# FFN weight tiles prepared three steps ahead instead of two, in a ring of six

## Chip, cores and metric

One core of a Trainium2 chip runs the whole kernel. The metric is the device time of one execution in microseconds (us); lower is better. The engines are PE (TensorE, matmul; PEld is its weight load), DVE (VectorE), ACT (ScalarE), POOL (GpSimd) and SP (SyncE, which issues DMAs here). Each has its own instruction queue and works through it in order; they meet through semaphores.

## What is computed

A transformer block with adaptive layer norms: an additive attention with running sums, and then a mixture of 16 experts, of which each token uses 6, plus a shared expert. There are two batches (B) of 512 tokens with 256 features.

```python
mod = silu(c) @ wmod                       # sa, ca, ga, sb, cb, gb: shifts, scales, gates
h = layernorm(x) * (1 + ca) + sa
x = x + ga * attention(h)
h = layernorm(x) * (1 + cb) + sb
x = x + gb * ffn(h)

def attention(h):                          # h goes through a second layernorm first
    q, k, v = h @ Wq.T + bq, h @ Wk.T + bk, h @ Wv.T + bv
    qw = exp((q @ Wqa.T + bqa) / 16);  qw = qw / cumsum(qw)
    mixed = cumsum(qw * q) * k
    kw = exp((mixed @ Wka.T + bka) / 16);  kw = kw / cumsum(kw)
    return cumsum(kw * mixed) * v

def ffn(x):                                # E = 16 experts of 176 rows, a shared one of 352
    combine = normalized top 6 of softmax(x @ gate_w.T)
    out = sum over e of combine[:, e] * ((silu(x @ g[e].T) * (x @ u[e].T)) @ w2[e].T)
    return out + shared expert, without a weight
```

## The kernel before

**Numbers in two halves.** Every large product is made from a high half (fp32r) and a low half (what the high half leaves over), in three passes: high by high, low weights by high data, high weights by low data (L386, L387, L395).

**The feed-forward part.** The rows of all experts and of the shared one are laid end to end and cut into 25 steps of 128 rows (STEPS), of which the first three hold the shared expert. Both batches go through all of them, so there are 50 steps: 0 to 24 for the first batch, 25 to 49 for the second. In step s PE makes the gate product (`up_g`, 6 matmuls of 512 columns), the up product (`up_u`, 6) and then the down product of step s - 3 (`down`, 6; the distance is LAG = 3). On the way from up to down, ACT does silu; DVE multiplies by the routing weight of each expert (L971, from rows broadcast by DMA into `cwide`) and by silu (L976); ACT makes the high half of the activation (`act_high`, L659) and DVE its low half (`act_low`, L983).

**A step's weight tile.** SP loads it by DMA (384 KB) into one of three `stage` buffers (STAGE); a load waits until POOL is through with the buffer's last tile (`wl_ready`). ACT copies it to the high half `wh` (`weight_high`, L587), and POOL subtracts that to get the low half `wl` (`weight_low`, L280). `wh` and `wl` are rings of six slots (RING), which are free again when the down product that read them has ended:

```python
act.wait_ge(tile_in[r % STAGE], ...)
if r >= RING:
    act.wait_ge(down_done, s - RING + 1)
act.activation(wh[:, r % RING, :], stage[:, r % STAGE, :], ACT.Copy).then_inc(wh_ready, 1)
```

LEAD = 2 says how many steps ahead of PE's step ACT and POOL do this. In step s, ACT's queue holds `act_high(s-1)`, `silu(s)`, whatever attention outputs are due, and `weight_high(s + LEAD)`, in this order; POOL's holds `weight_low(s + LEAD)` and what attention work is due behind it.

**The head and the mixed steps.** Before step 0 the first batch goes through the attention (up to about 78 us of the span). ACT copies the first LEAD tiles there, in front of `v0` (L681), and POOL makes `LEAD - 1` low halves between the mixing of the queries and the key products (L348) and one more behind them (L358). The second batch's attention, its third layer norm and its routing are woven into steps 0 to 25 of the first batch's feed-forward. PE takes a group of them behind the down product of a given step (SLOT): `ka0` in step 8, `ka1` in 9, the transposes `x0` and `x1` in 15 and 16, `n0` and `n1` in 19 and 20, the router in 21 and `cT` (the routing weights, transposed) in 25. DVE has its share of this between its products of steps 1 to 14 and 17 to 24 (`late`), and puts `act_low` of the step behind it. POOL takes the key products behind the tiles of steps 9 and 10, and `inverse_std(2, 1)`, which makes `rstd` for the third layer norm, behind the tile of step 18. ACT takes the router's exponential (`route_exp`) behind the copy of step 23.

**The loops.** From step 29 on for PE, DVE and ACT, and from 25 on for POOL, three turns of six steps run as a hardware loop; the rest is written out.

Of the kernel before, what the change touches and what calls it, by code (L numbers as in the profile page):

```python
# [49 lines left out]
RING = 6  # L50
STAGE = 3
CWIDE = 3
LEAD = 2
ROW_PRODUCTS = [(b, col) for b in range(B) for col in (D, 0)]
LAG = 3
PROJ = {"q": 0, "k": 1, "qa": 2, "v": 3, "ka": 4}
# [18 lines left out]
def adaln_block(nc, a):  # L75
    ctx = ExitStack()
    with ctx:
# [181 lines left out]
        def _(pool):  # L259
# [9 lines left out]
            def inverse_std(ln, b):  # L269

                t = slice(b * NT, (b + 1) * NT)
                pool.wait_ge(var_ready[ln], b + 1)
                mark(pool.tensor_scalar(var_eps[:, ln, t], mv[:, ln, t, 1], LN_EPS, None, ALU.add))
                settle()
                pool.tensor_tensor(rstd[:, ln, t], var_eps[:, ln, t], neg_half[:], ALU.pow).then_inc(rstd_ready[ln], 1)  # L275

            def weight_low(s, r):

                pool.wait_ge(wh_ready, s + 1)
                pool.tensor_tensor(wl[:, r % RING, :], stage[:, r % STAGE, 0:WCOLS],  # L280
                                   wh[:, r % RING, 0:WCOLS], ALU.subtract).then_inc(wl_ready, 1)
# [20 lines left out]
            def split_q(b, m):  # L302
                pool.wait_ge(group_out, NTH[b, f"q{m}"])
                pool.tensor_tensor(mxl[:, m, :], qkv[b][:, 0, m, :], mxh[:, m, :], ALU.subtract).then_inc(q_split, 1)
# [19 lines left out]
            def split_z(k):  # L324

                pool.wait_ge(group_out, NTH[1, f"z{k}"])
                pool.tensor_tensor(hl[1][:, k, :], hf[:, k, :], hh[1][:, k, :], ALU.subtract).then_inc(h2_split, 1)
# [19 lines left out]
            split_z(1)  # L347
            for s in range(LEAD - 1):  # L348
                weight_low(s, s)
# [6 lines left out]
            for m in range(KD):  # L356
                split_q(1, m)
            weight_low(LEAD - 1, LEAD - 1)  # L358
            inverse_std(2, 0)
            for m in range(KD):  # L360
                query_product(1, m)
            for s in range(STEPS):
                weight_low(s + LEAD, s + LEAD)
                for m in range(KD):
# [4 lines left out]
            first = STEPS  # L369
            n_loop = (2 * STEPS - LEAD - first) // RING * RING  # L370
            with pool.Fori(0, n_loop // RING) as turn:
                for r in range(first, first + RING):
                    weight_low(turn * RING + (r + LEAD), r + LEAD)
            for s in range(first + n_loop, 2 * STEPS - LEAD):
                weight_low(s + LEAD, s + LEAD)
# [755 lines left out]
```

## Time and profile before

| | |
|---|---|
| Median of 3 runs | 307.99 us (307.47 to 308.22) |
| The profiled execution | 308.18 us, span 306.4 us |
| PE busy | 274.7 us, 90% of the span |
| DVE busy | 213.2 us, 70% |
| ACT busy | 143.5 us, 47% |
| POOL busy | 143.1 us, 47% |
| Chain that ended last | PE 59%, DVE 24%, rest 17% |

The span runs from the first to the last instruction; all times inside the profile count from its start. Busy time is a mean over stages of different kinds: which engine sets the pace has to be read stage by stage. An engine that waits in its queue is idle in this count.

### The profile page before, as it was taken

How to read it: one execution, taken by the hardware profiler on the slowest of the kernel's cores; microseconds unless marked ns; L12 is line 12 of the kernel's file. 1: busy time of each engine (PE TensorE's matmuls, PEld its weight loads, DVE VectorE, ACT ScalarE, POOL GpSimd, SP SyncE). 2: the span in 40 equal slices, each digit the busy share in tenths (PEclk: the TensorE clock that was granted, in tenths of full speed). 3: DMA queues.
4: the chain of work that ended last, by engine and by line, in shares of the span. 5: the costliest groups of instructions: out<-in, count | busy, mean ns of one | idle time of the engine just before them, and what ended most of it. 6: DMA issues, size and time to landing. Idle time of an engine off the chain costs nothing.

```text
span 306.4 us, 3710 instructions
## 1 busy us (share of the span) xinstructions
PE 274.7 (90%) x1156; PEld 216.0 (70%) x1156; DVE 213.2 (70%) x349; ACT 143.5 (47%) x221; POOL 143.1 (47%) x99
## 2 busy tenths in 40 slices
PE   3868547969889899999999999999999999999995
PEld 2636434857768667788888788787888888888883
DVE  2999897996588998899857767626455454455452
ACT  4524623523552446974354467544544444544420
POOL 1492475797144445474536234443444443344400
PEclk9967957996999999999999999999999999999999
DMA  7940001001035444445455354347454555445101
GB/s 239 393 176 1 0 0 51 2 0 51 4 103 143 142 112 158 150 116 182 154 171 171 91 168 114 87 134 238 146 144 147 166 171 164 141 138 198 60 1 70
DMA packets 18352, 37.51 MB, mean 122 GB/s; under 512 B 2944, under 2 KB 4736, under 8 KB 18208
## 3 DMA queue, kind: packets, MB, share of 16 engines
q1 hardware_dynamic: 17424, 35.95, 37.5%
q10 hardware_dynamic: 912, 1.38, 1.3%
q8 instruction: 7, 0.11, 0.2%
q14 instruction: 9, 0.07, 0.1%
HBM read 36.20 MB, written 1.11 MB: 122 GB/s over the span
## 4 chain that ended last, share of the span: by engine, by line
PE 59%; DVE 24%; issue 4%; POOL 4%; ACT 3%; DMA 3%; SPq 0%; DVEq 0%; POOLq 0%; ACTq 0%
PE bank L386 19%; PE bank L395 19%; PE bank L387 19%; DVE xtok L785 3%; DVE run L859 2%; DVE stats L733 2%; DMA xtok<-in_x 2%; DVE run L810 1%; DVE xtok L772 1%; DVE act_l L983 1%; DMA cwide<-crows 1%; DVE bank L971 1%; DVE run L862 1%; PE bank L481 1%; DVE bank L976 1%
## 5 line engine op out<-in xcount | busy, mean ns | idle before, releaser
L280 POOL TENSOR_TENSOR wl<-stage,wh 128x768 fp32r<-128x768 f32 x50 | 95.4, 1909 | 117.9 <-ACT wh L587 117.9
L386 PE MATMUL bank<-hh,wh 128*128 128x512 f32 x200 | 80.2, 401 | 4.1 <-POOL wl L280 2.0
L387 PE MATMUL bank<-hh,wl 128*128 128x512 f32 x200 | 79.2, 396 | 0.0
L659 ACT ACTIVATE act_h<-bank 128x512 fp32r<-128x512 f32 x50 | 29.9, 598 | 84.3 <-DVE bank L976 77.6
L395 PE MATMUL bank<-hl,wh 128*128 128x512 f32 x200 | 62.9, 396 | 0.0
L971 DVE TENSOR_TENSOR bank<-bank,cwide 128x512 f32<-128x512 f32 x44 | 30.7, 697 | 36.8 <-PE bank L395 35.3
L983 DVE TENSOR_TENSOR act_l<-bank,act_h 128x512 fp32r<-128x512 f32 x50 | 34.2, 684 | 23.9 <-ACT act_h L659 23.8
L386 PEld LDWEIGHTS bank<-hh,wh 128*128 128x128 f32 x200 | 37.6, 188 | 14.8 <-POOL wl L280 3.3
L395 PEld LDWEIGHTS bank<-hl,wh 128*128 128x128 f32 x200 | 37.5, 188 | 9.0
L387 PEld LDWEIGHTS bank<-hh,wl 128*128 128x128 f32 x200 | 37.6, 188 | 8.3
L587 ACT ACTIVATE wh<-stage 128x768 fp32r<-128x768 f32 x50 | 41.9, 841 | 0.0
L976 DVE TENSOR_TENSOR bank<-sg,bank 128x512 f32<-128x512 f32 x50 | 34.8, 696 | 9.4 <-DVEq L973 3.9
L653 ACT ACTIVATE sg<-bank 128x512 f32<-128x512 f32 x50 | 29.8, 596 | 23.0 <-PE bank L395 22.7
L386 PE MATMUL bank<-act_h,wh 128*128 128x512 f32 x100 | 39.4, 394 | 0.0
L387 PE MATMUL bank<-act_h,wl 128*128 128x512 f32 x100 | 39.3, 393 | 0.0
L395 PE MATMUL bank<-act_l,wh 128*128 128x512 f32 x100 | 39.0, 390 | 0.0
L386 PEld LDWEIGHTS bank<-act_h,wh 128*128 128x128 f32 x100 | 18.8, 188 | 4.9 <-DVE xT L993 0.4
L395 PEld LDWEIGHTS bank<-act_l,wh 128*128 128x128 f32 x100 | 18.8, 188 | 4.3
L387 PEld LDWEIGHTS bank<-act_h,wl 128*128 128x128 f32 x100 | 18.8, 188 | 4.2
L785 DVE TENSOR_SCALAR xtok<-xtok,mv,rstd 128x256 f32<-128x256 f32 x16 | 11.8, 800 | 3.8 <-POOL rstd L275 3.8
L816 DVE RECIPROCAL run<-run 128x256 f32<-128x256 f32 x8 | 13.9, 1742 | 0.0
L287 POOL TENSOR_TENSOR qkv<-qkv,ew 128x512 f32<-128x512 f32 x8 | 11.3, 1421 | 5.0 <-ACT ew L622 4.9
(118 smaller groups left out, 315.2 us busy)
## 6 DMA issues: line engine op xcount, KB each, us to landing
stage<-in_tiles SPq DMA_DIRECT2D x50, 384.0 KB, 3.4
cwide<-crows SPq DMA_DIRECT2D x40, 128.0 KB, 3.5
cwide<-crows SPq DMA_DIRECT2D x8, 224.0 KB, 3.4
cwide<-crows SPq DMA_DIRECT2D x8, 192.0 KB, 3.6
qkv<-in_aw SPq DMA_DIRECT2D x5, 256.0 KB, 5.8
cwide<-crows SPq DMA_DIRECT2D x8, 160.0 KB, 3.4
xT<-in_xT SPq DMA_DIRECT2D x1, 1024.0 KB, 11.0
outT<-xT ACTq DMA_DIRECT2D x4, 256.0 KB, 2.9
```

Of the source, the lines that this page charges most:

```text
L280: pool.tensor_tensor(wl[:, r % RING, :], stage[:, r % STAGE, 0:WCOLS], wh[:, r % RING, 0:WCOLS], ALU.subtract).then_inc(wl_ready, 1)
L386: pe.matmul(out, wts_h[k], x_h[k], start=first and k == 0, stop=False)
L387: pe.matmul(out, wts_l[k], x_h[k], start=False, stop=False)
L395: ins = pe.matmul(out, wts_h[k], x_l[k], start=False, stop=last and k == n - 1)
L587: act.activation(wh[:, r % RING, :], stage[:, r % STAGE, :], ACT.Copy).then_inc(wh_ready, 1)
L653: act.activation(sg[:, r % 2, :], g_ps[r % 2][:], ACT.Silu).then_inc(silu_done, 1)
L659: act.activation(act_h[:, r % 3, :], u_ps[r % len(u_ps)][:], ACT.Copy).then_inc(acth_ready, 1)
L785: dve.tensor_scalar(tok(b, t), tok(b, t), mean(ln, b, t), inv(ln, b, t), ALU.subtract, ALU.mult).then_inc(done, 1)
L816: last[m] = mark(dve.reciprocal(run[:, m, c], run[:, m, c]))
L971: dve.tensor_tensor(u, u, cwide[:, r % CWIDE, :], ALU.mult).then_inc(weighted, 1)
L976: dve.tensor_tensor(u, sg[:, r % 2, :], u, ALU.mult).then_inc(act_ready, 1)
L983: dve.tensor_tensor(act_l[:, r % 3, :], u_ps[r % len(u_ps)][:], act_h[:, r % 3, :], ALU.subtract).then_inc(actl_ready, 1)
```

## The change

One constant. ACT and POOL prepare the tile of step s + 3 in step s; ACT copies three tiles in the head instead of two, and POOL makes two low halves before the key products instead of one. The number of instructions stays the same, and so do the rings, the three load buffers and LAG.

```diff
@@ -50,7 +50,7 @@
 RING = 6
 STAGE = 3
 CWIDE = 3
-LEAD = 2
+LEAD = 3
 ROW_PRODUCTS = [(b, col) for b in range(B) for col in (D, 0)]
 LAG = 3
```

In numbers: the wait of `weight_high` for tile s + 3 is on the down product of step s - 3; with LEAD = 2 the wait for tile s + 2 was on that of step s - 4.

## Rows read from the trace of the kernel before

**Rows 1.** PE by stretch: stretch, length, busy (instructions), granted clock, DMA share, GB/s.
```profile
125.00:168.70 43.70, 43.70 (x194) 1.00 0.50 153
169.70:297.00 127.30, 127.30 (x560) 1.00 0.45 139
```

**Rows 2.** Timeline, step 18: start, length, engine, line, operation; step 19 starts last.
```profile
160.36 0.40 PE L386 MATMUL bank<-hh,wh 128*128 128x512 f32 x1
...
162.46 0.84 ACT L587 ACTIVATE wh<-stage 128x768 fp32r<-128x768 f32 x1
...
163.37 1.84 POOL L280 TENSOR_TENSOR wl<-stage,wh 128x768 fp32r<-128x768 f32 x1 [1.83 <-ACT wh L587]
...
164.55 0.40 PE L386 MATMUL bank<-hh,wh 128*128 128x512 f32 x1
```

**Rows 3.** PE's waits from 84 to 126 us: total us, times, longest.
```profile
PE bank L386 <- POOL wl L280: 2.0, 3, 1.5
PE bank L386 <- issue: 1.0, 1, 1.0
```

**Rows 4.** DVE by stretch, columns as in rows 1.
```profile
98.30:121.40 23.10, 21.88 (x28) 1.00 0.50 154
```

**Rows 5.** The chain that ended last, 44 to 56 us: start, length.
```profile
53.44 1.24 DVE run L810
```

**Rows 6.** Groups of the page: busy us, mean ns, idle time before.
```profile
L659 ACT ACTIVATE act_h<-bank 128x512 fp32r<-128x512 f32 x50 | 29.9, 598 | 84.3 <-DVE bank L976 77.6
...
L983 DVE TENSOR_TENSOR act_l<-bank,act_h 128x512 fp32r<-128x512 f32 x50 | 34.2, 684 | 23.9 <-ACT act_h L659 23.8
```

**Rows 7.** Timeline, steps 8 and 9: DVE's subtractions for ka0, PE's step 9.
```profile
118.08 1.29 DVE L750 TENSOR_TENSOR mxl<-qkv,mxh 128x512 fp32r<-128x512 f32 x2
...
119.76 0.40 PE L386 MATMUL bank<-hh,wh 128*128 128x512 f32 x1
```

**Rows 8.** Timeline, head, 45 to 54 us; idle time before in brackets.
```profile
45.67 0.63 ACT L643 ACTIVATE mxh<-qkv 128x512 fp32r<-128x512 f32 x1 [6.08 <-POOL qkv L315]
...
47.05 1.66 POOL L327 TENSOR_TENSOR hl<-hf,hh 128x512 fp32r<-128x512 f32 x1
...
47.67 1.33 DVE L834 TENSOR_TENSOR qkv<-qkv 128x256 f32<-128x256 f32 x1
...
48.68 2.00 POOL L280 TENSOR_TENSOR wl<-stage,wh 128x768 fp32r<-128x768 f32 x1
```

**Rows 9.** Tile mxl on DVE, head: ns shortest, median, longest; first and last start.
```profile
L750 DVE TENSOR_TENSOR mxl<-qkv,mxh x2: 678/1492/2306, 48.9 to 51.2; 128x512 fp32r<-128x512 f32 x2
```

**Rows 10.** Timeline, steps 11 to 15: DVE's multiplications and sums, PE's x0.
```profile
136.85 0.63 DVE L822 TENSOR_TENSOR run<-run,qkv 128x512 f32<-128x512 f32 x1
...
144.10 0.68 DVE L822 TENSOR_TENSOR run<-run,qkv 128x512 f32<-128x512 f32 x1
...
149.15 1.29 DVE L851 TENSOR_TENSOR xT<-xT,qkv 128x512 f32<-128x512 f32 x2
...
151.16 0.60 PE L473 MATMUL bank<-ident,xT 128*128 128x128 f32 x4
```

**Rows 11.** Timeline, steps 18 and 19: POOL's rstd, the last transpose of n0.
```profile
165.49 1.04 POOL L275 TENSOR_TENSOR rstd<-var_eps,neg_half 128x4 f32<-128x4 f32 x1
...
169.59 0.33 PE L448 MATMUL bank<-ident,xtok 128*128 128x128 f32 x1 [0.36 <-DVE xtok L785]
```

**Rows 12.** Timeline, steps 23 to 25: router's table load, routing weights, PE's cT.
```profile
187.61 1.28 ACT L647 ACT_TABLE_LOAD   x1
...
195.16 0.22 DVE L961 TENSOR_TENSOR comb<-comb,small 128x64 f32<-128x64 f32 x1
...
197.23 0.60 PE L486 MATMUL bank<-ident,comb 128*16 128x128 f32 x4
```

**Rows 13.** PE in two slices of the head, columns as in rows 1.
```profile
50.00:51.00 1.00, 0.45 (x2) 1.00 0.00 0
52.00:53.00 1.00, 1.00 (x4) 0.50 0.75 283
```

## Prediction

> **What bounds the kernel now.** I read PE's busy time by stretch first, then whom PE waits for, then the other engines in the few stretches where PE is not full. From 125 us to 297 us TensorE works all the time [rows 1] but for one short hole near 169 us, and a step of the feed-forward loop takes 164.55 - 160.36 = 4.19 us there [rows 2]. In that half whatever holds PE back is paid in full, and weight tiles that are ready sooner bring nothing. Before 125 us PE does wait for weight tiles: 2.0 us in three waits for the low halves that POOL makes (L280), and 1.0 us that the profile calls "issue", in front of step 2, which ends when POOL is through with tile 2 [rows 3]. Those 3.0 us are all that an earlier preparation can aim at. The bound in that stretch is another engine, though: DVE is busy 21.88 of the 23.10 us from 98.3 to 121.4 [rows 4], and the rest are gaps between instructions that depend on each other. Before 84 us there is a serial chain of attention work, most of it on DVE; its scan at 53.44 [rows 5] will be needed below.
>
> **The change part by part.** The sum is made against the profiled execution: 306.4 us of span, 308.18 us of device time, so 1.8 us lie around the span, which the change doesn't touch. The median is 307.99, or 0.19 less.
>
> *Every step.* ScalarE's copy for step s+3 goes into the ring slot that step s-3 reads; before, the copy for step s+2 took the slot of step s-4. PE does the gate and up products of step s and then the down product of step s-3. So the copy's wait, met before step s began, is now met when PE ends step s. In the loop ScalarE does silu(s), waits for the end of step s, copies (0.84 us, [rows 2]) and only then makes the high half of the activation of step s, until now ahead of it. By itself that is worth nothing: copy and high half (0.60) end about 1.5 us into the next step, DVE's low half (0.68) at 2.2 us [rows 6], and DVE's next product can't start before 2.8 us, when PE has two thirds of the step behind it. That leaves 0.6 us of cover; without it each of some 20 steps would grow by what is missing. POOL's 1.84 us [rows 2] have a step and more until the tile is wanted. SP's tile loads wait for POOL's count alone and go out a step sooner, as do the row broadcasts queued behind them: nothing.
>
> *The waits removed, 84 to 122 us.* I followed steps 0 to 9. ScalarE and POOL keep their times, because each copy has the same place in the queue (with the next tile in it), behind an activation that DVE sets, and the new waits on step s-3 are met, since PE runs ahead. PE wins 1.0 us in step 2 and is 2.6 us ahead by step 8. It then comes to ka0, an attention product of the second batch, which needs the second of two DVE subtractions; that one is over at 118.08 + 1.29 = 119.37, and PE left ka0 for step 9 at 119.76 [rows 7]. It will come 2.6 us earlier and leave at the same time. **Gain 0**; bounds 0 and 3.0 us.
>
> *The head.* ScalarE copies a third tile at 39.6 us, inside 6.08 us of idle time [rows 8]: nothing. POOL makes a second low half before the key products, from 48.68 + 2.00 = 50.68 us on [rows 8], where it waited for ew, as did the scan of 53.44. But it has a neighbour. DVE's first mxl subtraction, begun when POOL's L280 was under way, took 2.306 us; the second, with POOL idle, 0.678 [rows 9]. A DVE operation on two SBUF operands stands still while POOL runs. Who comes next when both want to go on? DVE's product of 47.67 met POOL's subtraction of 47.05 to 48.71 and took 1.33 us for 256 columns, and POOL's L280 behind it took 2.00 where 1.84 is usual [rows 8, 2]: turn by turn, the longest waiting first. So when the first subtraction is over, at 51.2, it is POOL's turn with the new tile, and the second ends 1.84 us later than at 51.9. PE's ka0 of the first batch, ew and the scan [rows 5] follow it directly. **+1.84 us**; bounds 0 (DVE gets in first) and 1.84.
>
> The Trainium skill, page "SBUF — State Buffer", section "SBUF: two separate sides", has VectorE and GpSimd share a pair of ports as an exclusive lock: whichever starts first holds it for its whole instruction, the other fully blocks. Two engines that merely slow each other down would leave half of that term to POOL, which could spare it. The 2.306 us against 0.678 are those of a lock.
>
> *x0 of the second batch.* In steps 11 to 14 DVE is nearly full too, and POOL's tiles now lie 0.95 to 2.8 us behind a step's end. Step 15 ends at 151.16, where PE comes to x0 [rows 10]; steps 11 and 13 so end near 134.4 and 142.8, and POOL runs from 135.35 to 137.2 and from 143.75 to 145.6. DVE's multiplications of 136.85 and 144.10 [rows 10] fall into these: 0.35 us, and then, starting at 144.45, 1.15 us. The sums that x0 waits for ended at 149.15 + 1.29 = 150.44 [rows 10], 0.7 us early. **+0.8 us**; bounds 0 and 2, as one more collision or one less decides.
>
> *n0 of the second batch.* The queue that counts is POOL's: inverse_std of the third layer norm stands behind the weight tile of step 18. Now that tile's copy began at 162.46, right after silu, and rstd ended at 165.49 + 1.04 = 166.53 [rows 2, 11]. With the change the copy waits for the end of step 18 at 164.55, so it begins at 164.6, and rstd ends 164.6 - 162.46 = 2.15 us later. DVE's normalize and PE's transposes follow, and PE already waits 0.36 us for that normalize [rows 11]: no slack. **+2.15 us**; bounds 1.8 and 2.3.
>
> *cT of the second batch.* The router's exponential and its table load (187.61, [rows 12]) stand behind the copy of step 23 on ScalarE, which now has to wait for the end of that step: 188.85, two steps ahead of PE's cT at 197.23 [rows 12]. The table load so begins at 189.75, 2.14 us later. The routing weights were ready at 195.16 + 0.22 = 195.38 [rows 12]; DVE's gaps give back some 0.9 us of it, and a subtraction that meets POOL's next tile loses 1.0. Ready at 197.65. **+0.4 us**; bounds 0 and 1.
>
> *The tail.* The last three steps have no copy in them: 0.
>
> Sum: 0 + 1.84 + 0.8 + 2.15 + 0.4 = +5.2 us, or 308.18 + 5.2 = 313.4; on the median 313.2.
>
> **The rivals.** What a measurement of this kernel can tell from no change is about 0.3%, or 0.9 us.
> (a) *The removed waits are a gain.* If DVE isn't the bound at ka0, PE keeps the 3.0 us, and if POOL's collisions and queue don't come out as above, the time is 308.0 - 3.0 = 305.0. It decides if DVE gets 2.6 us of work out of the way before 119 us. Against it: DVE has 1.2 us of gaps there [rows 4].
> The Trainium skill, page "Perfetto Trace Analysis", section "Optimization Strategy", takes a gap that comes again and again, on the engine that should be saturated, as a sign that there is no room for the next tile; that would speak for (a). In this stretch the repeated gap is PE's and the full engine is DVE.
> (b) *Nothing shows*: the head's collision goes DVE's way and n0 finds slack, so within 0.9 us of 308.0. I can't find the slack.
> (c) *The head escapes*: DVE's second subtraction goes ahead of the new tile. 313.2 - 1.84 = 311.4.
> (d) *The clock falls.* PE's holes are gathered: about 3 of the 4.3 us in front of ka0's end, and 2.5 us at n0. Between 50 and 51 us PE was busy for 0.45 us, with holes like that around it, and the granted clock then went from 1.00 (2.4 GHz) to 0.50 (1.2 GHz) [rows 13], for 3.4 us in the neighbouring slices. At half the pace 3.4 us lose about 1.6 us of matmuls: 314.8 with one fall, 316.4 with two. Against it: the 1.5 us hole of step 6 [rows 3] had no fall behind it.
> (e) *The change does not reach the loop*: excluded, since every copy, low half and wait there takes its index from LEAD.
>
> **How the numbers follow.** The forecast, its terms within their bounds: 0.45; (d) 0.27; (c) 0.16; (a) 0.07; (b) 0.05. The range runs from n0 and cT alone (308.0 + 2.15 + 0.4, some 310.5) to two falls of the clock (316.4). Slower is 0.45 + 0.27 + 0.16 = 0.88, faster (a) 0.07, same (b) 0.05.
>
> **What would show it.** Right: PE has no waits for wl between 84 and 115 us but over 2 us more in front of step 9's first product; the head's second mxl subtraction takes about 2.5 us and the scan of 53.44 starts 1.8 us later; in front of the last n0 transposes PE waits about 2.5 us for DVE's normalize, with rstd 2.15 us further behind the end of step 17. Wrong: a scan at 53.44, a rstd that doesn't move, or a PE that is still ahead at 125 us. The forecast hangs most on the head and on n0; if both terms are off it fails.

## The result, and the profile after

The changed kernel takes 316.53 us (median of 4 runs, 315.22 to 318.09); beside it the kernel before took 307.94 (median of 4, 307.47 to 308.22). The ratio is 1.0282, with a 95% interval of 1.0231 to 1.0334: slower, and by 8.6 us where 5.2 had been forecast. The measured time is 0.13 us above the upper end of the range. The profiled execution took 315.22 us and is the shortest of the four. Medians count every run, while ratios leave out runs more than 1.5% above the fastest of the same kernel.

From its page (span, busy time by engine, two of the groups):

```profile
span 313.4 us, 3710 instructions
...
PE 278.6 (89%) x1156; PEld 217.5 (69%) x1156; DVE 214.9 (69%) x349; ACT 144.3 (46%) x221; POOL 142.8 (46%) x99
...
L587 ACT ACTIVATE wh<-stage 128x768 fp32r<-128x768 f32 x50 | 42.0, 845 | 68.3 <-PE bank L395 68.1
...
L983 DVE TENSOR_TENSOR act_l<-bank,act_h 128x512 fp32r<-128x512 f32 x50 | 34.2, 684 | 38.3 <-ACT act_h L659 38.2
```

No instruction is added. PE is busy 3.9 us longer with the same 1156 matmuls, at a mean granted clock of 0.940 where it was 0.950. What moved is who waits for whom: the copy (L587) now stands 68.1 us in all behind PE's low pass (L395), the end of a step, and DVE's low half waits 38.2 us for ACT's high half, where it was 23.8 [rows 6]. PE's waits from 100 to 230 us, all of them (total us, times, longest):

```profile
PE bank L448 <- DVE xtok L785: 2.1, 2, 1.6
PE bank L395 <- DVE mxl L750: 1.2, 1, 1.2
PE bank L473 <- DVE xT L851: 0.8, 1, 0.8
PE bank L386 <- ACT mxh L643: 0.8, 1, 0.8
PE bank L386 <- DVE xT L993: 0.7, 1, 0.7
PE bank L386 <- ACT ew L622: 0.5, 1, 0.5
PE bank L486 <- DVE comb L961: 0.4, 1, 0.4
```

The waits for `wl` [rows 3] are gone, and of those that have come (n0, L448; ka0, L395 and L643; x0, L473; finish, L993; cT, L486) each but those at ka0 lengthens the kernel. (The wait for ew, L622, is not new: the kernel before has it with 0.5 us.) To see by how much, I cut both spans at the same instructions; each stretch runs from the mark of the row above:

| up to the start of | before, us | after, us | grown | forecast |
|---|---|---|---|---|
| first scan (L810) | 53.44 | 55.02 | 1.58 | 1.84 |
| ka0's low pass (L395) | 65.38 | 66.16 | 0.78 | 0 |
| x0 (L473) | 32.34 | 33.35 | 1.01 | 0.8 |
| last transpose of n0 (L448) | 18.43 | 20.82 | 2.39 | 2.15 |
| cT (L486) | 27.64 | 28.18 | 0.54 | 0.4 |
| end of the span | 109.17 | 109.87 | 0.70 | 0 |
| sum | 306.4 | 313.4 | 7.0 | 5.2 |

**Head.** The tile mxl on DVE (shortest, median, longest ns; first and last start), and POOL's timeline beside it (start, length):

```profile
L750 DVE TENSOR_TENSOR mxl<-qkv,mxh x2: 2291/2296/2302, 48.9 to 51.1; 128x512 fp32r<-128x512 f32 x2
```
```profile
48.66 4.21 POOL L280 TENSOR_TENSOR wl<-stage,wh 128x768 fp32r<-128x768 f32 x2
```

POOL's two low halves follow each other, and either one stands in front of one subtraction: now both take 2.3 us, where the second took 0.68 [rows 9]. The scan itself scatters: it starts at 54.34 to 55.35 us in the seven traces of this study with both low halves in this place and at 52.52 to 53.44 in the seven others. The means are 1.8 us apart, so the 1.58 of this pair is on the low side.

**ka0.** DVE's timeline (start, length; in brackets the idle time before and its releaser), of the kernel before and then of the changed one; the second row of the changed one answers to the first of [rows 7]:

```profile
98.34 0.70 DVE L971 TENSOR_TENSOR bank<-bank,cwide 128x512 f32<-128x512 f32 x1 [1.41 <-DMA cwide<-crows]
```
```profile
100.70 0.70 DVE L971 TENSOR_TENSOR bank<-bank,cwide 128x512 f32<-128x512 f32 x1 [1.44 <-DMA cwide<-crows]
...
120.44 1.29 DVE L750 TENSOR_TENSOR mxl<-qkv,mxh 128x512 fp32r<-128x512 f32 x2
```

From DVE's first use of the broadcast routing rows to its subtractions for ka0 it is 118.08 - 98.34 = 19.74 us before and 120.44 - 100.70 = 19.74 us after. PE's new lead does not enter. The 0.78 us of this stretch lie ahead of 100.70: 0.36 between the scan and the first batch's routing weights (PE's cT of that batch starts 37.31 us behind the scan before, 37.67 after), and 0.42 between those and the rows that the DMA brings back (7.59 us before, 8.01 after).

**x0, n0 and finish.** Timeline of the changed kernel, rows of DVE, ACT, POOL and PE:

```profile
137.97 1.85 POOL L280 TENSOR_TENSOR wl<-stage,wh 128x768 fp32r<-128x768 f32 x1 [1.02 <-ACT wh L587]
...
139.21 1.16 DVE L822 TENSOR_TENSOR run<-run,qkv 128x512 f32<-128x512 f32 x1
...
146.34 1.85 POOL L280 TENSOR_TENSOR wl<-stage,wh 128x768 fp32r<-128x768 f32 x1 [2.33 <-ACT wh L587]
...
147.00 1.74 DVE L822 TENSOR_TENSOR run<-run,qkv 128x512 f32<-128x512 f32 x1
...
153.10 1.29 DVE L851 TENSOR_TENSOR xT<-xT,qkv 128x512 f32<-128x512 f32 x2
...
168.24 0.84 ACT L587 ACTIVATE wh<-stage 128x768 fp32r<-128x768 f32 x1 [2.25 <-PE bank L395]
...
169.16 1.85 POOL L280 TENSOR_TENSOR wl<-stage,wh 128x768 fp32r<-128x768 f32 x1 [2.34 <-ACT wh L587]
...
171.29 1.04 POOL L275 TENSOR_TENSOR rstd<-var_eps,neg_half 128x4 f32<-128x4 f32 x1
...
172.36 2.93 DVE L785 TENSOR_SCALAR xtok<-xtok,mv,rstd 128x256 f32<-128x256 f32 x4 [4.07 <-POOL rstd L275]
...
213.96 0.69 DVE L983 TENSOR_TENSOR act_l<-bank,act_h 128x512 fp32r<-128x512 f32 x1 [1.93 <-ACT act_h L659]
...
214.57 1.40 DVE L993 SCALAR_TENSOR_TENSOR xT<-bank,modT,xT 128x512 f32<-128x512 f32 x2
...
216.02 0.50 PE L386 MATMUL bank<-act_h,wh 128*128 128x512 f32 x1 [0.72 <-DVE xT L993]
```

The same two DVE rows at the end of the first batch in the kernel before:

```profile
206.90 0.69 DVE L983 TENSOR_TENSOR act_l<-bank,act_h 128x512 fp32r<-128x512 f32 x1 [1.20 <-ACT act_h L659]
207.51 1.40 DVE L993 SCALAR_TENSOR_TENSOR xT<-bank,modT,xT 128x512 f32<-128x512 f32 x2
```

The two multiplications of [rows 10] that had taken 0.63 and 0.68 us take 1.16 and 1.74, as each starts while POOL makes a low half (up to 139.82 and 148.19); the sums end at 153.10 + 1.29 = 154.39 and PE comes to x0 0.84 us too early. At n0 the chain is as drawn: end of the step (L395), copy, low half, `rstd`, normalize. At the end stands one that the prediction lacks: the first batch's result (L993, `finish(0)`) is in DVE's queue behind `act_low(27)`, which waits for a high half that ACT makes behind the later copy; PE's down product of step 25 then waits 0.72 us for the bank that `finish(0)` reads. In the kernel before, the copy ahead of that high half is over at 204.75, and no matmul of PE waits for `finish(0)`.

**The clock.** PE of the changed kernel by stretch (stretch, length, busy, granted clock, DMA share, GB/s): in steps 0 and 1, then around and behind the holes at ka0 and n0:

```profile
82.00:84.00 2.00, 2.00 (x8) 0.51 0.00 0
84.00:86.00 2.00, 2.00 (x7) 0.64 0.00 0
...
122.00:126.00 4.00, 4.00 (x18) 1.00 0.50 159
172.00:176.00 4.00, 1.85 (x9) 1.00 0.64 166
176.00:180.00 4.00, 4.00 (x19) 1.00 0.41 123
```

In this execution the granted clock keeps its upper level (2.4 GHz) behind both holes; it is at the lower one for some 3 us in steps 0 and 1, where the kernel before had 1.00. Other executions differ, as the next section shows.

### The profile page after: what moved, and what is told of

Read it like the earlier page. It is cut to its first block, busy times and chain, and to the rows that moved or that the text cites. A ratio compares the mean times of both kernels' runs of the same rounds, so it can differ in the third digit from the quotient of the medians.

```text
span 313.4 us, 3710 instructions
## 1 busy us (share of the span) xinstructions
PE 278.6 (89%) x1156; PEld 217.5 (69%) x1156; DVE 214.9 (69%) x349; ACT 144.3 (46%) x221; POOL 142.8 (46%) x99
## 4 chain that ended last, share of the span: by engine, by line
PE 56%; DVE 25%; POOL 6%; issue 5%; DMA 3%; ACT 3%; SPq 0%; DVEq 0%; ACTq 0%; POOLq 0%
PE bank L395 18%; PE bank L386 18%; PE bank L387 18%; DVE xtok L785 3%; DVE run L859 2%; DVE stats L733 2%; DVE mxl L750 2%; DMA xtok<-in_x 1%; DVE run L810 1%; DVE bank L971 1%; DVE xtok L772 1%; POOL rstd L275 1%; DMA cwide<-crows 1%; POOL wl L280 1%; PE bank L481 1%
## 5 line engine op out<-in xcount | busy, mean ns | idle before, releaser
L587 ACT ACTIVATE wh<-stage 128x768 fp32r<-128x768 f32 x50 | 42.0, 845 | 68.3 <-PE bank L395 68.1
L395 PE MATMUL bank<-hl,wh 128*128 128x512 f32 x200 | 63.6, 399 | 0.0
L983 DVE TENSOR_TENSOR act_l<-bank,act_h 128x512 fp32r<-128x512 f32 x50 | 34.2, 684 | 38.3 <-ACT act_h L659 38.2
L395 PEld LDWEIGHTS bank<-hl,wh 128*128 128x128 f32 x200 | 38.0, 191 | 9.1
L395 PE MATMUL bank<-act_l,wh 128*128 128x512 f32 x100 | 38.9, 389 | 0.0
L395 PEld LDWEIGHTS bank<-act_l,wh 128*128 128x128 f32 x100 | 18.8, 188 | 4.3
L386 PE MATMUL bank<-h2h,awh 128*128 128x512 f32 x12 | 7.2, 598 | 7.0 <-DVE run L862 6.6
```

Of the source, the lines that this page charges most:

```text
L386: pe.matmul(out, wts_h[k], x_h[k], start=first and k == 0, stop=False)
L395: ins = pe.matmul(out, wts_h[k], x_l[k], start=False, stop=last and k == n - 1)
L983: dve.tensor_tensor(act_l[:, r % 3, :], u_ps[r % len(u_ps)][:], act_h[:, r % 3, :], ALU.subtract).then_inc(actl_ready, 1)
```

## The experiments

**The later wait alone.** The kernel before, with the copy made to wait for one down product more, the event for which the changed kernel's copy waits; nothing is prepared earlier and the head is as before.

```diff
-                    act.wait_ge(down_done, s - RING + 1)
+                    act.wait_ge(down_done, s - RING + 2)
```

> LEAD stays 2, but each copy waits for the down product one step later than it has to: the later wait alone, without any earlier preparation. Theory: x0, n0, cT and the finish of the first batch are late as in the changed kernel, the head is not: 308.0 + 0.85 + 2.3 + 0.5 + 0.7 = 312.3 us, and PE keeps its 2 us of waits for weight tiles near 102 to 113 us. Rival, the cost is all of the head and its clock: 308.0.

Measured: 313.53 us (median of 6, 311.46 to 315.63), ratio 1.0193 (1.0155 to 1.0231). PE's waits from 100 to 230 us in its trace:

```profile
PE bank L448 <- DVE xtok L785: 2.1, 2, 1.6
PE bank L386 <- POOL wl L280: 1.2, 3, 0.8
PE bank L473 <- DVE xT L851: 0.8, 1, 0.8
PE bank L386 <- DVE xT L993: 0.7, 1, 0.7
PE bank L386 <- ACT ew L622: 0.4, 1, 0.4
PE bank L486 <- DVE comb L961: 0.4, 1, 0.4
```

Four of the changed kernel's waits, each of the same length, and none at ka0. By the same marks its stretches from ka0 on are 33.32, 20.80, 28.14 and 109.97 us: 0.98 + 2.37 + 0.50 + 0.80 = 4.65 us more than before. So the larger part of the loss comes from the later wait for the ring slot alone. The median is 5.5 us above the kernel before beside it (308.02). The trace is that of the shortest of the six runs, 311.46 us: its two stretches up to ka0 (52.84 and 64.63 us) are 1.4 us shorter than in the first trace of the kernel before, and it doesn't show what the 0.9 us between 4.65 and 5.5 are.

**The head put back.** The changed kernel with POOL's low halves where the kernel before had them, and the third behind the second batch's query products.

```diff
-            for s in range(LEAD - 1):
-                weight_low(s, s)
+            weight_low(0, 0)
...
-            weight_low(LEAD - 1, LEAD - 1)
+            weight_low(1, 1)
...
+            weight_low(2, 2)
```

> LEAD 3, with POOL's low halves in the head one before the key products as in the kernel before, one in front of the third layer norm, and the third one behind the query products. Theory: the scan is back at 53.4 us and the time falls by about 1.6 us against the changed kernel, 316.5 to 314.9, give or take the clock's 0.8. Rival, the head's delay is taken up later: no change, 316.5.

Measured: 315.88 us (6 runs, 313.79 to 318.94), ratio 1.0238 (1.0197 to 1.0280): by time alone not to be told from the changed kernel. In the trace, mxl on DVE, and a wait of PE between 60 and 100 us:

```profile
L750 DVE TENSOR_TENSOR mxl<-qkv,mxh x2: 679/1492/2306, 48.7 to 50.9; 128x512 fp32r<-128x512 f32 x2
```
```profile
PE bank L481 <- DVE hl L750: 0.9, 1, 0.9
```

The second subtraction is short again and the scan starts at 53.22. But the third low half now meets another subtraction of DVE (hl), for which PE's router waits 0.9 us, and PE's cT of the first batch starts 38.73 us behind the scan, 1.06 us later than in the changed kernel. The head's term is real; in its new place the tile costs a good part of it again.

**Everything moved out of the way.** The changed kernel, with the head as above but the third low half behind a wait for that subtraction, and with the four steps that stood behind a later copy or tile put ahead of it. x0 is left as it is.

```diff
+            pool.wait_ge(h_split, KD)
             weight_low(2, 2)
...
+                if s == SLOT["x1"] + 2:
+                    inverse_std(2, 1)
                 weight_low(s + LEAD, s + LEAD)
...
+                if s == SLOT["router"] + 2:
+                    route_exp(1)
                 weight_high(s + LEAD, s + LEAD)
...
-                act_low(s, s)
                 if s == STEPS + LAG - 1:
                     finish(0)
+                act_low(s, s)
```

> LEAD 3, with what stands behind the later copies moved ahead of them: the head's third low half on POOL behind the query products and behind DVE's split of the first batch, rstd ahead of the tile of step 18, the router's exponential ahead of the copy of step 23, the finish of the first batch ahead of the low half of step 27. Theory: head 1.6, n0 2.3, cT 0.5 and finish 0.7 are gone and x0's 0.85 stays, with up to 1.6 us for the clock behind ka0 in some runs: 308.0 + 0.85 = 308.9, up to 310.5. Rival, the delays come back at the next wait: 313 or more.

Measured: 308.81 us (12 runs, 307.92 to 312.82), the kernel before beside it 308.19 (29 runs, 306.67 to 312.24); ratio 1.0029 (0.9990 to 1.0068). PE's waits from 120 to 230 us (lines one further), in the trace of one of its longer runs (312.81 us; the granted clock is at 0.50 from 79.35 to 89.59 us and behind ka0):

```profile
PE bank L396 <- DVE mxl L751: 1.2, 1, 1.2
PE bank L474 <- DVE xT L852: 0.8, 1, 0.8
PE bank L387 <- ACT mxh L644: 0.4, 1, 0.4
```

The waits at n0, cT and finish are gone, and with them all but some 0.6 us of the loss, which the interval does not tell from nothing. The wait at x0 is still there, and so may be part of the 0.6. The steps were moved together; that each move takes away its own wait is read from the trace. The later wait as such costs next to nothing here when nothing urgent stands behind it; the loss is one of order in the queues.

**Earlier preparation without the later wait.** A ring of seven slots (the copy waits for the same down product as before), the loops written out, and the head as in the last kernel; and as its control the kernel before with the loops written out.

```diff
-RING = 6
+RING = 7
...
-            n_loop = (2 * STEPS - first) // RING * RING
+            n_loop = 0
```

> LEAD 3 with a ring of seven slots, so that the copy's wait is on the down product of step s-4 as with LEAD 2, and the head as in the run above; the loops are written out. It has the earlier preparation without the later wait. Theory: PE's waits for weight tiles go and nothing is won, since DVE sets the end of ka0: the time of the written-out kernel before (about 308), up to 1.6 us more where the clock falls behind ka0. Rival, the removed waits are worth their 3.0 us: 305.0.

> The kernel before (LEAD 2, six slots) with its loops written out, nothing else: what ring7_head has to be compared with. Both theories: 308.0, within 0.5 us.

Measured: ring of seven 308.10 us (12 runs, 307.34 to 312.96), ratio 0.9960 (0.9921 to 1.0000); control 307.73 (12 runs, 306.71 to 311.29), ratio 0.9993 (0.9951 to 1.0034). PE's waits of the ring of seven from 100 to 230 us, and of the control from 84 to 126 us the one for `wl`:

```profile
PE bank L396 <- DVE mxl L751: 1.2, 1, 1.2
PE bank L387 <- ACT mxh L644: 0.7, 1, 0.7
PE bank L387 <- ACT ew L623: 0.5, 1, 0.5
PE bank L449 <- DVE xtok L786: 0.4, 1, 0.4
```
```profile
PE bank L386 <- POOL wl L280: 1.9, 3, 1.5
```

The control has the waits for `wl`, the ring of seven has none; it waits 1.2 + 0.7 us at ka0 in their place and is no faster. By the marks of the table above, the two traces agree within 0.02 us in each stretch from ka0 on (32.35 and 32.33, 18.49 twice, 27.63 twice, 109.15 and 109.13 us): without the later wait none of the delays at x0, n0, cT and finish is there. The distance of 19.74 us on DVE, from the routing rows to ka0's subtractions, is 19.73 or 19.74 in all 14 traces of this study, whatever PE, the ring and the lead do. Rival (a) falls.

**The same kernels again.** No edit; a trace of each. The changed kernel five times, the kernel before once.

> The changed kernel once more, for a second trace. Theory: the four delays of the first trace (scan of the head 1.6 us late, x0 0.85, n0 2.3, cT 0.5) and the wait in front of step 28's down product (0.7) stand at the same places; what makes other runs longer than 315.2 us is one or two more stretches at granted clock 0.50, each with 0.8 to 1.6 us of lost matmuls, behind PE's holes at ka0 (near 118 us) or n0 (near 174 us). Rival: the clock does the same in every run and the extra time is DVE's or POOL's, with longer waits at the same places.

> As again_a: the delays at the same places within 0.2 us, and a time that differs from the first by the number and place of stretches at granted clock 0.50. Rival: equal clocks, other waits.

> The changed kernel once more, for a trace of one of its longer runs. Theory: the delays of the first trace stand at the same places, and what makes a run longer than 315.2 us is more time at granted clock 0.50 where PE or DVE sets the end: in steps 0 and 1 (near 80 to 90 us), behind ka0 or behind n0. Rival: the same clock, with longer waits on DVE, POOL or a DMA.

> The changed kernel, as in again_c. Theory: what is above 315.2 us is time at granted clock 0.50 in steps 0 and 1, behind ka0 or behind n0. Rival: longer waits at an equal clock.

> The changed kernel, as in again_c. Theory: what is above 315.2 us is time at granted clock 0.50 in steps 0 and 1, behind ka0 or behind n0. Rival: longer waits at an equal clock.

> The kernel before, for a second trace: 307.5 to 308.5 us with the granted clock at 1.00 from 76 us on, or about 311 us with a stretch at 0.50 in steps 0 and 1. Rival: 311 us with the clock at 1.00.

Measured, in this order: 315.61, 315.71, 320.25, 315.76 and 320.56 us; the kernel before 311.00. PE by stretch in the third of them, and then in the kernel before (to be set beside `79.00:89.00`, clock 1.00, of its first trace):

```profile
82.00:91.00 9.00, 9.00 (x31) 0.51 0.01 2
...
126.00:128.00 2.00, 2.00 (x6) 0.50 0.19 66
180.00:182.00 2.00, 2.00 (x6) 0.50 0.62 188
```
```profile
79.00:89.00 10.00, 10.00 (x33) 0.53 0.01 2
126.00:200.00 74.00, 73.17 (x330) 1.00 0.48 144
```

Cut at the same marks, the stretches of the changed kernel's six traces in us, with the granted clock's falls to the lower level (1.2 GHz):

| trace | scan to ka0 | ka0 to x0 | n0 to cT | falls |
|---|---|---|---|---|
| profile after | 66.16 | 33.35 | 28.18 | short one in steps 0, 1 |
| first | 65.38 | 35.20 | 28.15 | short one, ka0 |
| second | 65.50 | 35.21 | 28.15 | short one, ka0 |
| third | 68.73 | 34.16 | 29.51 | long one in steps 0 to 2, ka0, n0 |
| fourth | 64.92 | 34.24 | 29.55 | ka0, n0 |
| fifth | 69.34 | 34.18 | 29.56 | long one, ka0, n0 |

A fall behind n0 costs about 1.4 us and one behind ka0 0.8 to 1.9: 0.8 to 0.9 in the last three traces, where the clock is at the lower level for 3.4 us, and 1.9 in the first and second, where it is there for 6.8. The long one in the steps 0 to 2 costs 3 to 4 us; the kernel before has it too (68.67 us there in its second trace, 65.38 in its first), so it isn't the change's. x0 to n0 is 20.78 to 20.82 us in all six, and cT to the end 109.87 to 109.95: these terms don't vary. Of the 5.0 us between the profile after and the third trace, 4.7 lie in the three stretches of the table.

**The holes filled.** The changed kernel with useless matmuls in front of ka0 (8) and n0 (9), which PE does while it would wait.

```diff
+                        if name in ("ka0", "n0"):
+                            pe.wait_ge(group_out, NTH[1, name] - 1)
+                            for _ in range(8 if name == "ka0" else 9):
+                                pe.matmul(side_ps[:], wh[:, s % RING, 0:P], hh[0][:, 0, :], start=True, stop=True)
```

> The changed kernel, with 8 matmuls of no use in front of ka0 and 9 in front of n0, into a bank that is free there, so that PE isn't idle while it waits; nobody waits for them. Theory: the granted clock stays at 1.00 behind ka0 and n0, and the time falls to that of the runs without a fall there, some 314.5 to 315.2, with less scatter than 315.2 to 318.1. Rival, the clock costs nothing there or falls regardless: 316, or more by the added work (4 us at most).

Measured: 316.74 us (6 runs, 313.64 to 317.31), ratio 1.0244 (1.0179 to 1.0309). Two of PE's waits from 100 to 230 us:

```profile
PE bank L395 <- DVE mxl L754: 0.7, 1, 0.7
...
PE bank L448 <- DVE xtok L789: 0.6, 1, 0.6
```

The holes are smaller (0.7 and 0.6 us, of 1.2 and 2.1), and in the one trace there is no fall behind them; but there was none in the profile after either, and neither the time nor the scatter shrank. It settles nothing about the clock.

## Why the prediction was right or wrong

The sign and the mechanism of most terms were right, the size was not: 5.2 us forecast, 8.6 measured. Step by step:

- *The removed waits, gain 0:* held, by the ring of seven. The bound was named too late in the chain, though. I saw DVE full from 98.3 us [rows 4] and did not ask what it had waited for at 98.3: the DMA of the routing rows. That landing plus 19.74 us of DVE sets ka0.
- *Head +1.84:* 1.58 to the scan in this pair of traces, 1.8 between the means of all. Turn by turn between DVE and POOL held, and so did the waiting: 2.291 and 2.302 us of the two subtractions. The Trainium skill, page "SBUF — State Buffer", section "SBUF: two separate sides", calls it an exclusive lock held for a whole instruction; the two durations agree.
- *x0 +0.8:* 1.01, by collisions of the two multiplications named, of 0.53 and 1.06 us (0.35 and 1.15 forecast).
- *n0 +2.15, cT +0.4:* 2.39 and 0.54; the kernel with the later wait alone has 2.37 and 0.50.
- *The tail, 0:* the step that failed as a mechanism. "The last three steps have no copy in them" is true of the end of the second batch and overlooks `finish(0)` in step 27, behind an `act_low` whose high half the copy now delays: 0.70 us. In the first part I had named this very delay of `act_low`, looked for the 0.6 us of cover in front of DVE's next product, and did not list what else DVE had in its queue there.
- *Rival (d), kept out of the sum:* the other step that failed. With the terms as measured the sum without the clock is 1.58 + 1.01 + 2.39 + 0.54 + 0.70 = 6.2 us, or 308.2 + 6.2 = 314.4. The median lies 2.1 above that. In the profiled execution 0.78 of it is the stretch up to ka0: 0.36 go with the short fall in steps 0 and 1 (beside the kernel whose router waits, six traces have that fall, and all six have 37.66 to 37.69 us from the scan to the first cT; two of them are the kernels with the loops written out, which lack the later wait), 0.42 with a later landing of the routing rows. The other 1.3 us is the distance of the median from that execution. The runs between weren't traced; the executions that were show a fall behind ka0 in five of six and behind n0 in three, at 0.8 to 1.9 and about 1.4 us, where I gave falls 27 in 100 by the one example of the head [rows 13]. That such falls make up the 1.3 us is argued from these traces, not shown for those runs. The long fall in steps 0 to 2 may have a part in it too, and it isn't the change's: eleven of the 29 runs of the kernel before that were timed beside the kernel with everything moved took over 310.5 us (its traced run with that fall took 311.00), but none of the four beside the result.

Of the rivals, (b) falls with the waits seen, (c) with the 2.3 us of the second subtraction, and (a) with the ring of seven: 308.10 against 307.73. The Trainium skill, page "Perfetto Trace Analysis", section "Optimization Strategy", says that repeated gaps on the engine that should be saturated can mean a lack of room for the next tile. Here the three gaps (2.0 us) went with the longer lead, with six slots as with seven, and the time did not fall with them, so in this stretch they were no sign that more room would win time.

Left open: the full price of the scatter (315.2 to 320.6 us in the changed kernel), since the filled holes did not separate it, and what fixes the time of the rows' landing, 6.65 to 8.32 us behind cT of the first batch in 14 traces, with the change and without it. A kernel faster than the one before was not found.

## What to carry to other kernels

Preparing further ahead in a ring of the same size moves the wait for a free slot later by as much; ask which event now frees the slot, and list everything that stands behind that wait in its engine's queue and, one engine on, behind its result: every layer norm, exponential or last sum among it is a term, down to the last use. Where PE waits for a tile, look ahead to its next meeting with another engine, and follow that engine back to what it waited for last, before counting the wait as a gain. And gathered holes may cost more than their length, by the clock that is granted behind them (seen behind such holes here, not shown to come from them): give that a term, not only a rival.

## What the hardware showed that I had not expected

- The granted clock fell to 0.50 behind PE's holes at ka0 (1.2 us, and 0.2 to 0.8 ahead of it) in five of six traces of the same kernel and stayed at 1.00 in the sixth; behind n0 it fell in three of six. A hole of the same length at n0 thus costs its length in one execution and about 1.4 us more in the next. The kernel with the later wait alone has the 2.1 us of waits at n0, and the ring of seven the 1.2 + 0.7 us at ka0, and neither trace has a fall there.
- In steps 0 to 2 it stayed at the lower level for some 10 us in one of two traces of the kernel before (311.00 us) and in two of six of the changed one (320.25 and 320.56), in code that the change leaves in place.
- The way of the routing rows, from PE's transposed weights through DRAM to DVE's first use of them, scattered by 1.7 us over the 14 traces of this study (6.65 to 8.32), with DVE's 19.74 us behind it constant to 0.01.
